# Second weight span loaded ahead of the first modulation rows, the rows on ScalarE's queue, the gates on GpSimd, the output weight in four loads

## The diff under test

The diff moves the load of the second weight span, and all later loads of the start, ahead of the wait for the modulation rows on SyncE's queue. The first rows are stored and loaded by ScalarE's queue. The other rows are copied by ScalarE instead of VectorE, and both gate groups are computed by GpSimd, in another sequence of operations, before its first rotary sum. VectorE makes the low half of the second span before the first rows. The output weight is loaded in four parts ahead of the swaps of chunks 8, 10, 12 and 14, and the other rows are stored ahead of chunk 6 and loaded ahead of chunk 11.

```diff
@@ -203,7 +203,8 @@
         x0_loaded, x1_loaded, x_loaded = sem("x0_loaded"), sem("x1_loaded"), sem("x_loaded")
         wmod_loaded = [sem(f"wmod_loaded{k}") for k in range(2)]
         wqkv_loaded = [sem(f"wqkv_loaded{k}") for k in range(4)]
-        wo_loaded = sem("wo_loaded")
+        wo_loaded = [sem(f"wo_loaded{k}") for k in range(4)]
+        mod_a_stored, rows_copied, gate_step = sem("mod_a_stored"), sem("rows_copied"), sem("gate_step")
         small_loaded = sem("small_loaded")
         consts_set = sem("consts_set")
 
@@ -399,23 +400,25 @@
 
             load_span(0)
             sp.dma_start(wm[:, :, 2 * D:], wmod_k[:, :, 2 * D:]).then_inc(wmod_loaded[1], 16)
+            load_span(1)
             sp.dma_start(tc[:, :], tabc.rearrange("(a n) -> a n", a=1).to_broadcast([128, tabc.shape[0]])).then_inc(small_loaded, 16)
             sp.dma_start(tok[:, :], tokc[:, :]).then_inc(small_loaded, 16)
-
-            def mod_rows(dst, b, a, n, done):
-                sp.dma_start(dst, mscr[bass.ds(b, 1), a * D:(a + n) * D].to_broadcast([128, n * D])).then_inc(done, 16)
-
-            ra, rb = (t[:, :, :].rearrange("p a b -> p (a b)") for t in (rows_a, rows_b))
-            sp.wait_ge(mod_step, 2)
-            sp.dma_start(mscr[:, 0:2 * D], mrow_a).then_inc(mod_stored, 16)
-            sp.wait_ge(mod_stored, 16)
-            mod_rows(ra, 0, 0, 2, rows_a_loaded)
-            load_span(1)
             sp.dma_start(ropes[:, :, :], rope.rearrange("c p s -> p c s")).then_inc(small_loaded, 16)
             sp.dma_start(gate_f[:, :, :], gate_t.rearrange("(k p) e -> p k e", p=128)).then_inc(small_loaded, 16)
             load_span(2)
             load_span(3)
             sp.dma_start(xs[:, TT:2 * TT, :], xd[:, TT:2 * TT, :]).then_inc(x1_loaded, 16)
+
+            def mod_rows(dst, b, a, n, done):
+                sp.dma_start(dst, mscr[bass.ds(b, 1), a * D:(a + n) * D].to_broadcast([128, n * D])).then_inc(done, 16)
+
+            ra, rb = (t[:, :, :].rearrange("p a b -> p (a b)") for t in (rows_a, rows_b))
+
+            def load_wo(q):
+
+                w = NH // WO_PARTS
+                sp.dma_start(wo_st[:, q * w * D:(q + 1) * w * D].rearrange("p (h d) -> p h d", h=w),
+                             wo_t.rearrange("(h p) d -> p h d", p=128)[:, q * w:(q + 1) * w, :]).then_inc(wo_loaded[q], 16)
 
             def swap_halves(b, n):
 
@@ -432,14 +435,14 @@
                 swap_halves(0, n)
             for b in range(B):
                 for n in range(NKV, NQK):
-                    if b == 0 and n == 8:
+                    if b == 0 and n == 6:
+                        sp.wait_ge(gate_step, 11)
+                        sp.dma_start(mscr[:, 2 * D:], mrow_b).then_inc(mod_stored, 16)
+                    if b == 0 and n in (8, 10, 12, 14):
                         sp.wait_ge(weights_lo_set, 4 * KK)
-                        sp.dma_start(wo_st.rearrange("p (h d) -> p h d", h=NH),
-                                     wo_t.rearrange("(h p) d -> p h d", p=128)).then_inc(wo_loaded, 16)
-                    if b == 0 and n == NQK - 2:
-                        sp.wait_ge(mod_step, 16)
-                        sp.dma_start(mscr[:, 2 * D:], mrow_b).then_inc(mod_stored, 16)
-                        sp.wait_ge(mod_stored, 32)
+                        load_wo(n // 2 - 4)
+                    if b == 0 and n == 11:
+                        sp.wait_ge(mod_stored, 16)
                         mod_rows(rb, 0, 2, 3, rows_b_loaded)
                     swap_halves(b, n)
                 if b == 0:
@@ -651,6 +654,24 @@
 
             pool.wait_ge(consts_set, 12)
             inverse_std(0)
+
+            def gate_rows(a, neg, ab, at):
+
+                m = mrow_b[:, a * D:(a + 1) * D]
+                nc.gpsimd.tensor_scalar(neg, m, 0.0, 2.0, ALU.is_ge, ALU.mult).then_inc(gate_step, 1)
+                pool.wait_ge(gate_step, at + 1)
+                nc.gpsimd.tensor_scalar(neg, neg, -1.0, 1.0, ALU.add, ALU.mult).then_inc(gate_step, 1)
+                pool.wait_ge(gate_step, at + 2)
+                nc.gpsimd.tensor_tensor(ab, m, neg, ALU.mult).then_inc(gate_step, 1)
+                pool.wait_ge(gate_step, at + 3)
+                nc.gpsimd.tensor_scalar(ab, ab, 0.25, 1.0, ALU.max, ALU.mult).then_inc(gate_step, 1)
+                pool.wait_ge(gate_step, at + 4)
+                nc.gpsimd.tensor_tensor(m, neg, ab, ALU.mult).then_inc(gate_step, 1)
+
+            pool.wait_ge(rows_copied, 1)
+            nc.gpsimd.tensor_scalar(mrow_b[:, 2 * D:3 * D], mrow_b[:, 2 * D:3 * D], 1.0, 1.0, ALU.add, ALU.mult).then_inc(gate_step, 1)
+            gate_rows(0, mneg, mabs, 1)
+            gate_rows(3, mneg2, mabs2, 6)
             pool.wait_ge(small_loaded, 64)
             for b in range(B):
                 project_phase(b)
@@ -727,7 +748,7 @@
             def wo_hi_part(q):
 
                 w = NH // WO_PARTS
-                act.wait_ge(wo_loaded, 16)
+                act.wait_ge(wo_loaded[q], 16)
                 nc.scalar.activation(wo_hi[:, q * w:(q + 1) * w, :].rearrange("p a b -> p (a b)"),
                                      wo_st[:, q * w * D:(q + 1) * w * D], ACT.Copy, scale=WSCALE).then_inc(weights_hi_set, 1)
 
@@ -766,7 +787,7 @@
                     bank, at, w = PT_EVAC[n]
                     act.wait_ge(probs_transposed, (b * NH + h) * PTB + (n + 1))
                     if b == 0 and h == 0 and n == 0:
-                        act.wait_ge(mod_stored, 32)
+                        act.wait_ge(mod_stored, 16)
                     nc.scalar.activation(pt_hi[:, h % 2, at:at + w], ps[:, bank, 0:w], ACT.Copy,
                                          scale=PSCALE).then_inc(probs_t_hi, 1)
 
@@ -841,10 +862,18 @@
                     nc.scalar.copy(hi, st).then_inc(piece_hi_set, 1)
 
             span_hi(0)
+            act.wait_ge(mod_step, 2)
+            act.dma_start(mscr[:, 0:2 * D], mrow_a).then_inc(mod_a_stored, 16)
+            act.wait_ge(mod_a_stored, 16)
+            act.dma_start(rows_a[:, :, :].rearrange("p a b -> p (a b)"),
+                          mscr[0:1, 0:2 * D].to_broadcast([128, 2 * D])).then_inc(rows_a_loaded, 16)
+            span_hi(1)
             for m in range(2):
                 rows_hi(0, m)
-            for s in (1, 2, 3):
-                span_hi(s)
+            act.wait_ge(mod_product, 2)
+            nc.scalar.copy(mrow_b, ps[0:B, 6:8, :].rearrange("p a b -> p (a b)")).then_inc(rows_copied, 1)
+            span_hi(2)
+            span_hi(3)
             for b in range(B):
                 project_phase(b)
                 attention(b)
@@ -964,29 +993,6 @@
             dve.wait_ge(mod_step, 1)
             nc.vector.tensor_scalar(mrow_a[:, D:], mrow_a[:, D:], 1.0, None, ALU.add).then_inc(mod_step, 1)
 
-            def other_rows():
-
-                dve.wait_ge(mod_product, 2)
-                nc.vector.tensor_copy(mrow_b, ps[0:B, 6:8, :].rearrange("p a b -> p (a b)")).then_inc(mod_step, 1)
-                dve.wait_ge(mod_step, 3)
-                m = mrow_b[:, 2 * D:3 * D]
-                nc.vector.tensor_scalar(m, m, 1.0, None, ALU.add).then_inc(mod_step, 1)
-
-            def gate_rows(j):
-
-                a, neg, ab = ((0, mneg, mabs), (3, mneg2, mabs2))[j]
-                m = mrow_b[:, a * D:(a + 1) * D]
-                nc.vector.tensor_scalar(neg, m, -1.0, None, ALU.mult).then_inc(mod_step, 1)
-                dve.wait_ge(mod_step, 5 + 6 * j)
-                nc.vector.tensor_tensor(ab, m, neg, ALU.max).then_inc(mod_step, 1)
-                dve.wait_ge(mod_step, 6 + 6 * j)
-                nc.vector.tensor_scalar(neg, m, 0.0, 2.0, ALU.is_ge, ALU.mult).then_inc(mod_step, 1)
-                nc.vector.tensor_scalar(ab, ab, 0.25, None, ALU.max).then_inc(mod_step, 1)
-                dve.wait_ge(mod_step, 8 + 6 * j)
-                nc.vector.tensor_scalar(neg, neg, 1.0, None, ALU.subtract).then_inc(mod_step, 1)
-                dve.wait_ge(mod_step, 9 + 6 * j)
-                nc.vector.tensor_tensor(m, neg, ab, ALU.mult).then_inc(mod_step, 1)
-
             def span_lo(s):
 
                 a, b, f = SPANS[s]
@@ -1083,8 +1089,6 @@
                     rot_products(b, n)
                     if b == 0 and n in (1, 3):
                         span_lo(2 + n // 2)
-                    if b == 0 and n in (8, 10):
-                        gate_rows(n // 2 - 4)
                     if b + 1 < B:
                         if n == 4:
                             if b == 0:
@@ -1231,6 +1235,7 @@
                 nc.vector.tensor_copy(idxs[:, :, :], posf[:, :, :]).then_inc(dest_rows_ready, 1)
 
             span_lo(0)
+            span_lo(1)
             for m in range(2):
                 for i in (2 * m, 2 * m + 1):
                     modulate_first(0, i)
@@ -1238,9 +1243,7 @@
                     modulate_first_rest(0, i)
             for m in range(2):
                 rows_lo(0, m)
-            other_rows()
             dve.wait_ge(small_loaded, 64)
-            span_lo(1)
```

(2 more changed lines are left out.)

## What the kernel has to compute

```python
mod = (silu(c) @ wmod).reshape(8, 6, 1, 256)
sa, ca, ga, sb, cb, gb = (mod[:, k] for k in range(6))
ga = (2 * (ga >= 0) - 1) * maximum(abs(ga), 0.25)
gb = (2 * (gb >= 0) - 1) * maximum(abs(gb), 0.25)
h = layernorm(x) * (1 + ca) + sa
# attention: q, k, v = h @ Wq.T, h @ Wk.T, h @ Wv.T; q, k = rope(q), rope(k)
# softmax(causal(q k^T / sqrt(128))) v, then @ Wo.T
x = x + ga * attention(h, Wq, Wk, Wv, Wo)
h = layernorm(x) * (1 + cb) + sb
# experts: softmax(h @ gate_w.T), the best two of 15, weighted sum of their
# swiglu(h, w1[i], w3[i], w2[i]), plus the shared expert's swiglu
x = x + gb * experts(h)
```

## Where the time went without the edit

| what | before |
|---|---|
| time, median of 3 runs | 1422.81 us |
| the profiled execution: its own time, and its span | 1422.92 us, 1421.3 us |
| busy over the span | PE 1298.6, DVE 1271.4, POOL 877.1, ACT 809.3 us |
| busy in 20 to 40 us, of 20 us | PE 14.59, DVE 18.52, ACT 7.89, POOL 6.45 us; granted PE clock 0.84 |
| busy in 40 to 60 us, of 20 us | PE 14.93, DVE 19.45, ACT 5.24, POOL 8.81 us; granted PE clock 0.76 |
| busy in 60 to 80 us, of 20 us | PE 15.55, DVE 19.64, ACT 7.73, POOL 9.07 us; granted PE clock 0.91 |
| idle of POOL before its rotary sums at 56.88 us, ended by the swap transfers | 7.00 us |
| rotary swap (rt<-rot), median from issue to landing, in 0 to 110 us | 2.3 us |
| load of the output weight (xs<-wo_t), 2048 KB, from issue to landing | 10.4 us |

### One profiled run, no edit

How to read it: one execution, slowest core, us unless ns; L and a number is a source line. 1 busy time by engine, 2 the same in 40 slices (tenths; PEclk the granted TensorE clock), 3 DMA queues, 4 the chain that set the end, 5 groups by cost and what they waited for, 6 DMA issues and landing times. The chain is left out here.

```text
span 1421.3 us, 29490 instructions
## 1 busy us (share of the span) xinstructions
PE 1298.6 (91%) x9791; PEld 906.9 (64%) x9791; DVE 1271.4 (89%) x2891; ACT 809.3 (57%) x2233; POOL 877.1 (62%) x1100
## 2 busy tenths in 40 slices
PE   6679999999999999999999999999998788999970
PEld 2246766766676667667666766676666676688860
DVE  6989899999999989998999999997888679899978
ACT  2259537843882497358537844883498365444430
POOL 2465458657955774787478657955774727655550
PEclk8899999999999999999999999999999899999995
DMA  6422231123103310421141123104302534344429
GB/s 229 126 66 85 50 75 38 35 72 93 50 1 99 80 35 9 120 53 35 38 105 38 35 67 98 41 2 105 75 27 103 164 122 141 111 128 126 127 64 345
DMA packets 79824, 121.32 MB, mean 85 GB/s; under 512 B 11848, under 2 KB 49867, under 8 KB 78813
## 3 DMA queue, kind: packets, MB, share of 16 engines
q1 hardware_dynamic: 67772, 96.18, 24.8%
q0 software_dynamic: 7680, 19.06, 4.0%
q10 hardware_dynamic: 4224, 4.19, 0.8%
HBM read 49.96 MB, written 29.57 MB: 56 GB/s over the span
## 5 line engine op out<-in xcount | busy, mean ns | idle before, releaser
L595 POOL TENSOR_TENSOR pr<-pr,rinv 128x512 f32<-128x512 f32 (+3 forms) x512 | 362.6, 739 | 157.9 <-DVE rinv L1050 157.3
L585 POOL TENSOR_TENSOR rot<-rot,rt 128x512 f32<-128x512 f32 x160 | 207.9, 1305 | 210.3 <-DMA rt<-rot 209.4
L760 ACT ACTIVATE pr<-ps,negm 128x512 f32<-128x512 f32 (+3 forms) x512 | 266.5, 537 | 99.6 <-DVE negm L1045 96.9
L1045 DVE TENSOR_REDUCE negm<-ps 128x1 f32<-128x512 f32 (+3 forms) x512 | 221.2, 477 | 21.7 <-PE ps L1544 20.9
L746 ACT CAST qk_hi<-rot 128x512 f16<-128x512 f32 x160 | 99.2, 620 | 231.6 <-POOL rot L585 231.5
L1056 DVE SCALAR_TENSOR_TENSOR pt_lo<-ps,pt_hi 128x512 f16<-128x512 f32 (+1 forms) x384 | 215.3, 589 | 4.1 <-ACT pt_hi L770 4.1
L1027 DVE TENSOR_TENSOR rot<-ps,ropes 128x1024 f32<-128x1024 f32 x160 | 194.5, 1220 | 26.4 <-PE ps L1452 20.0
L770 ACT ACTIVATE pt_hi<-ps 128x512 f16<-128x512 f32 (+1 forms) x384 | 188.4, 533 | 18.3 <-PE ps L1563 14.4
L1563 PE MATMUL ps<-ident,pr 128*128 128x128 f32 x1280 | 172.8, 277 | 18.0 <-DVE pt_lo L1056 16.1
L1563 PEld LDWEIGHTS ps<-ident,pr 128*128 128x128 f32 x1280 | 140.3, 142 | 35.4 <-DVE pt_lo L1056 19.1
L1450 PE MATMUL ps<-qk_hi 128*128 128x512 f16 (+3 forms) x512 | 153.6, 300 | 7.1 <-ACT pr L760 7.1
(11 more groups left out here) (212 smaller groups left out, 3053.9 us busy)
## 6 DMA issues: line engine op xcount, KB each, us to landing
rt<-rot SPq DMA_DIRECT2D x320, 128.0 KB, 2.3
xt<-expert_in SPq DMA_DIRECT2D x80, 130.0 KB, 2.1
yk<-results SPq DMA_DIRECT2D x16, 512.0 KB, 8.8
stage<-w_t SPq DMA_DIRECT2D x4, 1408.0 KB, 6.1
expert_in<-hm_b SPq DMA_DIRECT2D x8, 512.0 KB, 5.3
xt<-expert_in SPq DMA_DIRECT2D x32, 128.0 KB, 3.1
out<-yk ACTq DMA_DIRECT2D x8, 512.0 KB, 7.0
rows_b<-mod_rows SPq DMA_DIRECT2D x8, 384.0 KB, 3.9
```

The source lines that it names most:

```text
L585: nc.gpsimd.tensor_tensor(rt1[:, r, :], rt1[:, r, :], rt2[:, r, :], ALU.subtract).then_inc(qk_rotated, 1)
L595: last = nc.gpsimd.tensor_tensor(p, p, rinv[:, slot, i:i + 1].to_broadcast([128, w]), ALU.mult)
L760: nc.scalar.activation(pr[:, slot, P_AT[i]:P_AT[i] + w], ps[:, bank, col:col + w], ACT.Exp, bias=negm[:, slot, i:i + 1], accum_out=rsum[:, ...
L1045: nc.vector.tensor_reduce(negm[:, slot, i:i + 1], ps[:, bank, col:col + 128 * (i + 1)], AX.X, ALU.max, negate=True).then_inc(max_ready, 1)
```

## Forecast, written ahead of the run

VectorE was taken to set the pace from the first modulation rows to the first head's probabilities. The terms 1 + 8 - 1.5 - 1.5 gave 6 us won, so 1416.8 us, range 1411 to 1421.

## Timing with the edit

Change in run time: +0.24%.

The changed kernel took 1425.24 us (median of 13 runs, 1424.44 to 1428.61); the kernel before, in runs beside it, 1422.12 us (13 runs, 1420.64 to 1423.62). The ratio is 1.0024, with a 95% interval of 1.0016 to 1.0032: slower by 2 to 5 us, where 1416.8 us was forecast. The profiled execution after took 1428.61 us, span 1427.0 us, the longest of its 13 and 3.4 us above their median; that of before took 1422.92 us. So the traces are compared mainly at the start of the kernel, and the totals by the medians.

A forecast was written before the change was run, and what follows sets the result against it.

The forecast's parts named there:

- VectorE sets the pace from 16 to 89 us: From the first modulation rows (16.35 us) to the first head's probabilities (about 89 us), VectorE works with one listed gap, 1.23 us.
- the two gate groups, 8.0 us of VectorE, would be won: Gates at 47.88 to 50.92 and 55.95 to 60.90 us leave VectorE's saturated part: 3.0 and 5.0 us, together 8.0.
- the gates fit GpSimd's idle stretch at the price of 1 us: In GpSimd's 19.81 us idle before the first rotary sum, eleven operations of roughly 0.6 us may delay it about 1 us.
- the rows would lose 1.5 us to the loads ahead: At the start, the first modulation rows compete with weight loads queued ahead of them, at a cost of 1.5 us.
- the strongest way to the slower side: Queued loads, about 4 MB, delay the first rows' store and load some 12 us: about 1427 us; chance of slower 0.09.
- of the 3.8 us between the transposed rows and the first rotary product only 1 us would be won: Copy with addition and second span's low half leave VectorE there; TensorE's first projection needs about 2.5 us, so 1 us.
- TensorE and the swap round trip would eat 1 to 2 us: Once VectorE has less to do, these two take back 1 to 2 us of the gain, 1.5 in the sum.
- four small loads of the output weight shorten the 7.00 us wait of GpSimd for swaps: Splitting the output weight load shortens GpSimd's 7.00 us swap wait, which otherwise would show once VectorE is faster.
- what happens at the start reaches the end: Behind the stage up to the first probabilities work goes on in the same order, so the start's saving should reach the end.

## Afterwards

### Why the prediction was wrong

The main cause of the slower time: the first modulation rows reached VectorE 4.8 us later (21.15 instead of 16.35 us), because some 3.7 MB of loads (two weight spans of 1 MB, one of 0.5, the rotary table and a batch of 0.5 each, a small table) had been put ahead of their wait and filled the DMA engines; and moving the gates from VectorE to GpSimd, which was forecast to win 8.0 us and so to pay for everything, won 0.2. The stage from the first rotary product to the first head's probabilities became 1.3 us shorter, 63.96 instead of 65.25 us; with the gates put back on VectorE, the other rows stored late again as before and the rest of the change kept, it took 64.19, so 1.1 us of that came from elsewhere in the change. The stage so ended 2.8 us late, and the kernel took 1425.24 us instead of 1422.12.

With the later loads held until the rows were there, the first rotary product came 3.2 us earlier in the changed kernel and the stage ended 2.5 us earlier, level with before. In the total this is less firmly shown. The hold lowered the ratio to the kernel before from 1.0034 to 1.0010 (3.4 us) with the gates back on VectorE, and from 1.0058 to 1.0025 (4.7 us) with the gates behind GpSimd's sums of chunks 8 and 10, but only from 1.0024 to 1.0018 (0.9 us) with the gates where the change put them. Each of these differences is uncertain by 2 to 3 us, an estimate from the intervals of the ratios.

Point by point:

- That VectorE sets the pace from 16 to 89 us "without a gap" was read from its busy time, and this is the step from which the others follow. Its busy time holds more than its own work. The subtraction that makes the low half of a query or key averaged 854 ns in that stage before and 1074 ns after, on the same shapes; one instruction that takes 0.47 us elsewhere lasted 5.40 us in a run whose GpSimd was late with its sums. That these are waits for GpSimd is read from what GpSimd does meanwhile.
- That the two gate groups, 8.0 us of VectorE, would be won was the term that failed: making them on VectorE instead of GpSimd, with all else but the store of the other rows as changed, lengthened the stage by 0.2 us (63.96 to 64.19), and with the rows early it was the same, 64.60 us with the gates on GpSimd and 64.61 with them on VectorE. The traces show where the gain went. At the place of the two groups the 8.0 us were won: the delay against the kernel before falls from 9.76 to 1.78 us there. But it had grown from 4.07 to 9.76 us ahead of it, between the first and the fifth rotary product, beside the gates on GpSimd and the sums that they had held back: the low halves of the fourth weight span took 2.55 and 1.75 us instead of 0.72 and 0.68. With the gates back on VectorE the delay at the fifth product was 4.94 us. And of the 8.0 us at least 2 were waiting already: back on VectorE, in the changed kernel, the gates took 5.8 us, and before the change one gate operation on 8 by 256 values took 0.28 us at one place and 1.38 at another, where GpSimd was making sums.
- Leaving the gates out altogether shortened the stage by 2.6 us (63.96 to 61.34) and the time by 5 us by the ratios (1.0024 to 0.9989). The two don't agree, and no run settles which is nearer; neither is 8.0.
- Why VectorE's instructions grow: the Trainium skill, "SBUF — State Buffer", section "Who interferes with whom", says that a VectorE instruction with two SBUF inputs contends with a GpSimd instruction that reads SBUF, over ports that the two share. The traces agree for the subtraction above, with two SBUF inputs, and for the rotary products, with one input in PSUM, which stayed at 1217 to 1221 ns. The gate operation that went from 0.28 to 1.38 us has one SBUF input, and this rule doesn't cover it.
- That the gates fit GpSimd's idle stretch at the price of 1 us failed too. They took 10.7 us there instead of the 6.6 estimated (eleven at 0.6): a comparison on 8 by 256 values took 1.10 us on GpSimd and a maximum 1.07, once 1.92 beside VectorE's work on two SBUF inputs. The first rotary sum came 7.8 us later, 3.7 us more than the late start explains, and VectorE lost 4.8 us by the fifth rotary product (44.33 us, and 39.51 with the gates back on VectorE). Still, the place was the better one: with the gates behind the sums of chunks 8 and 10 the stage took 68.54 us instead of 63.96.
- That the rows would lose 1.5 us to the loads ahead was the right mechanism with the wrong size: 4.8 us. The store of 16 KB, issued at 10.1 us in both kernels, took 5.0 us to land instead of 1.5 (the DMA engines' busy share in 10 to 15 us was 1.02 after and 0.48 before), and the load behind it 5.9 instead of 4.7. The prediction named it as the strongest way to the slower side too, there at 12 us, which was too large. The Trainium skill, "DMA: Bandwidth & Descriptors", section "Issuing engines are not separate DMA queues", says that transfers issued by different engines run on the same 16 DMA engines and interleave. The trace agrees: on a queue of their own the rows were late all the same, and with fewer loads in flight, on the same queue, VectorE did not wait for them.
- That of the 3.8 us between the transposed rows and the first rotary product only 1 us would be won, since TensorE's projection takes most of it, held: VectorE now waits 2.91 us for TensorE there, and the two delays (4.80 at the rows, 4.07 at the product) differ by 0.7 us.
- That TensorE and the swap round trip would eat 1 to 2 us once VectorE has less to do had about the right size: behind the place of the gates VectorE lost 1.0 us again, and 1.65 with the loads held. But it lost them mostly in longer instructions of its own, not in waits for TensorE.
- That four small loads of the output weight shorten the 7.00 us wait of GpSimd for swaps held: while they ran, from 55 to 79 us, the longest wait for a swap was 2.84 us. It was not run alone, and what it is worth stays open.
- That what happens at the start reaches the end held in the main: 2.8 us at the first probabilities, 2.3 at the first residual, 3.1 in the median time.

So the miss adds up. The stage was forecast to end 6 us early and ended 2.8 late, 8.8 us apart. Of these, 3.6 lie ahead of the first rotary product (0.5 us late by the forecast, 4.07 measured) and 5.2 in the stage (6.5 us won by the forecast, 1.3 measured). The rows turned the result to slower; the gates took away the gain that would have covered them.

What stays open: with the loads held and the gates on GpSimd the stage ends level with before (91.26 against 91.01 us), and in that trace the last of the eight gated residuals of attention is level too (1124.1 against 1123.9); yet the time is 1424.27 us, ratio 1.0018. Its trace loses 1 us behind that point, where the experts begin (VectorE writes the same output tile of an expert at 1159.16 against 1157.92 us). No run isolates that stretch. Runs of the same kernel also scatter by up to 5.8 us (1418.24 to 1424.03 with the gates left out), so single traces settle the start of the kernel better than its total. And since the time was level with before once the gates were left out, with the rows still late, the totals alone don't divide the 3.1 us between the rows and the gates; the division above rests on the traces of the start.

### What to carry to other kernels

A small store and reload on the critical path was held up here by bulk loads in flight, and a queue of its own did not free it: hold bulk loads that nobody needs yet until it has landed, and see whether the total follows. Before work is moved from VectorE to GpSimd, compare the durations of one and the same VectorE instruction with and without GpSimd at work beside it; where it grows, the busy time of VectorE may count waits, and the move may gain little. An idle stretch of GpSimd is not free either: the gates in it ran past its end, and VectorE lost 4.8 us by its fifth rotary product. Price an operation's share of a saturated stretch by leaving it out once: 8.0 us of gate work were worth 2.6 us in the stage and 5 in the time.

### What was not expected of the hardware

- A VectorE instruction grew by more than the length of any one GpSimd instruction beside it: 5.40 us for an instruction that takes 0.47 us elsewhere, with the gates behind GpSimd's later sums, beside seven GpSimd instructions that followed each other without a pause from 73.07 to 79.11 us. The profile counts all of it as busy.
- GpSimd took 1.10 us for a comparison and a multiplication on 8 by 256 values, at a time when VectorE was idle, and 0.40 us for an addition and a multiplication on as many. On VectorE such operations took 0.27 to 0.28 us undisturbed.
- A store of 16 KB landed 1.5 us after its issue with the DMA engines half idle (busy share 0.51 meanwhile), and 4.2 to 5.5 us after it with them fuller (14.30 - 10.11 us with the later loads held, busy share 0.80; 15.61 - 10.06 with the gates back on VectorE and nothing held).
